# A transformer block's kernel: nine-row FFN bias, value bias row before the last weighted sum, and a sixth key tile turned into values

## The chip, the cores and the metric

One Trainium2 chip, 8 cores. Each core computes two of the sixteen batch rows with the same program; the cores don't talk to each other. The time is device microseconds of the slowest core, 114.85 us before the change (median of 3 runs, 114.49 to 115.55).

## The reference

x is (16, 64, 512), ctx is (16, 1601, 512), all float32. Cut to what is computed:

```python
x = x + cross_attention(layernorm(x), ctx, ctx)       # one head of width 512, 1601 keys, softmax over keys
x = x + latent_attention(layernorm(x))                # 16 heads of 32, q and k through 32x32 maps, rotary, causal, l2o, c_proj
def bitlinear(x, W, b):                               # W in {-1, 0, 1} times its mean absolute value
    w_scale = clip(mean(abs(W)), EPS)
    Wq = clip(round(W / w_scale), -1, 1) * w_scale
    x_scale = clip(max(abs(x), axis=-1), EPS)
    xq = clip(round(x * 127 / x_scale), -128, 127) * x_scale / 127
    return xq @ Wq.T + b
x = x + bitlinear(gelu(bitlinear(layernorm(x), W1, b1)), W2, b2)   # 512 -> 2048 -> 512
```

## The kernel before

The program is written engine by engine in `build`: a list of instructions for SyncE (SP, all large loads), GpSimd (POOL), TensorE (PE), ScalarE (ACT) and VectorE (DVE), each worked off in order, with semaphores between them. Nothing reorders anything: an instruction that waits holds up all that stand behind it on its engine. A core's 128 rows (2 batch rows of 64 tokens) are the partitions.

*Cross-attention.* The query is first multiplied by Wq and Wk, so that ctx, laid out with features on partitions (key_area), can be scored without a key projection. The 1601 keys are 13 tiles of up to 128 in four chunks (4, 3, 3, 3 tiles). `score(c)` makes the scores of a chunk (L387), VectorE takes the row maximum (L843 to L847), ScalarE the exponentials (L674, L678), `turn_probs` transposes them (L409), ScalarE copies them out, `mix_values` sums values with these weights (L428), VectorE adds to acc (L860, L869). Values are ctx again with keys on partitions (val_area). TURNED_TILES = 5: the first five tiles are not loaded a second time but made from key_area by `turn_keys` (L400), four transposes for each tile and batch row (a "unit", numbered 0 to 9) into one of three PSUM banks (TURN_BANKS), which ScalarE (even units) and VectorE (odd) copy to val_area. The other tiles are loaded (vals_in). The order on TensorE is: value bias row (`spread_row("bv")`, L369), score(0), turn_keys(0), score(1), turn_probs(0), turn_keys(1), score(2), turn_probs(1), mix(0), score(3), turn_probs(2), mix(1), turn_probs(3), mix(2), mix(3). Wv is applied to the sum afterwards (L473); GpSimd has meanwhile added bv to x (xb, L309), VectorE makes x1 (L918) and its moments (L830).

*Latent attention.* Products with c_attn's three parts (L495, L335), block-diagonal maps (`blocks`, six 128x128 tables loaded whole), rotary tables (`rope`), a mask added through TensorE (L484). The query's last map (L529, L530) gets its offset on ScalarE (qf_t, L745), in whose list three absolute sums of W1 strips (L696) stand ahead. Then scores (L546), softmax, output maps, c_proj (L596), x2 (L1009) and its moments.

*FFN.* W1 and W2 come in four strips each into the memory of keys and values, once these are used up. Their mean absolute values are taken by ScalarE (L696) and, for strip 2 of W2, by VectorE (L1004). GpSimd divides and rounds the strips to int16 (L304; strip 0 of W2 is ScalarE's, L785), VectorE clamps them to -1..1 in bf16 (L881). x2 is quantised on VectorE (L1014 to L1026). The first product (L625) has 16 matmuls of 512 columns. Its bias b1 lies spread over all 128 partitions (b1_row, a load of 1024 KB): for column groups 0 and 1 VectorE adds it to the result (L1045) ahead of the gelu, for groups 2 and 3 TensorE multiplies it with a diagonal of inverse scales into the same bank first (L606). Then maximum (L1049), quantisation, transposes (L633), second product (L648) and the last sum (L1078).

`keep_warm` (L363) issues matmuls with no use of their result.

## Time and profile before

| | before |
|---|---|
| median of 3 runs | 114.85 us |
| the profiled execution | 115.88 us |
| span of its slowest core (2) | 114.3 us |
| spans of all cores | 110.4 to 114.3 us |
| TensorE busy | 102.7 us (90%) |
| VectorE, ScalarE, GpSimd busy | 49.0, 44.5, 22.1 us |
| moved by DMA | 28.79 MB, mean 252 GB/s |
| chain that ended last | PE 63%, DMA 14%, DVE 8% |

A row of the timeline is: start in us, us it lasts, engine, line, operation, out<-in with forms, how many, and in brackets how long the engine had idled and what released it. Neighbouring instructions of one form are merged, and a matmul in float32 counts as two passes, except a transpose. Matmuls overlap by their fill time, so the difference of two starts tells more than a length. PEclk is the clock granted to TensorE in tenths of 2.4 GHz.

### The profile page before, as it was taken

The page shows a single profiled execution, that of the slowest core. Times are in us where ns is not written, and L with a number is a line of the kernel's source. Part 1 is how long each engine was busy: PE and PEld are TensorE (multiplying, and loading weights), DVE is VectorE, ACT ScalarE, POOL GpSimd, SP SyncE. Part 2 cuts the span into 40 slices and gives each one's busy share as a digit, 9 for nine tenths or more (in the row PEclk, how much of TensorE's full clock was granted, in tenths as well). Part 3 has the DMA queues.
Part 4 walks back from the last instruction along what each step waited for, and adds up shares of the span by engine and source line. Part 5 has one row for each costly group of instructions (what it writes and reads, how often), then busy time and mean ns, then how long its engine had stood idle before and what let it go on. Part 6 is the DMA issues. An engine that isn't in the chain of part 4 may idle for free.

```text
span 114.3 us, 2148 instructions; the slowest of 8 cores (110.4 to 114.3 us)
## 1 busy us (share of the span) xinstructions
PE 102.7 (90%) x738; PEld 72.0 (63%) x739; DVE 49.0 (43%) x124; ACT 44.5 (39%) x79; POOL 22.1 (19%) x22
## 2 busy tenths in 40 slices
PE   3998999799999999999979999599899569999790
PEld 3997984167543443364459986498775569459680
DVE  0320200067234243331540268179461978288932
ACT  1320013046062115001230265897879342594640
POOL 6100001300000000000042000000999051297000
PEclk9999999999999999999999999999999976999999
DMA  1799999999999999999999999999999400000002
GB/s 55 171 265 302 327 344 292 366 343 333 325 346 321 363 337 252 303 405 337 327 327 361 338 310 330 341 338 338 335 321 332 172 17 0 0 6 0 0 0 92
DMA packets 5439, 28.79 MB, mean 252 GB/s; under 512 B 739, under 2 KB 1379, under 8 KB 2998
## 3 DMA queue, kind: packets, MB, share of 16 engines
q1 hardware_dynamic: 5280, 28.65, 75.8%
q8 instruction: 6, 0.10, 0.4%
q14 instruction: 3, 0.02, 0.1%
q10 hardware_dynamic: 150, 0.02, 0.1%
HBM read 28.40 MB, written 0.26 MB: 251 GB/s over the span
## 4 chain that ended last, share of the span: by engine, by line
PE 63%; DMA 14%; DVE 8%; issue 6%; SPq 3%; ACT 2%; POOL 0%; DVEq 0%; ACTq 0%; POOLq 0%
DMA key_area<-in_keys 14%; PE psum L428 10%; PE psum L387 8%; PE psum L335 6%; PE psum L363 6%; PE psum L400 4%; SPq L234 3%; PE psum L495 3%; PE psum L473 3%; PE psum L596 3%; PE psum L648 3%; PE psum L330 2%; PE psum L409 2%; PE psum L606 2%; DVE small L1049 2%
## 5 line engine op out<-in xcount | busy, mean ns | idle before, releaser
L363 PE MATMUL psum<-ones 128*128 128x128 f32 x128 | 20.4, 322 | 4.0 <-DVE small L833 2.1
L363 PEld LDWEIGHTS psum<-ones 128*128 128x128 f32 x128 | 19.5, 235 | 6.2 <-issue 5.9
L387 PE MATMUL psum<-key_area,v_t 128*64 128x384 f32 (+2 forms) x64 | 11.8, 505 | 0.8 <-DMA key_area<-in_keys 0.8
L304 POOL TENSOR_SCALAR key_area<-key_area,small 128x2048 int16<-128x2048 f32 x4 | 8.8, 2208 | 19.1 <-DVE small L984 19.1
L696 ACT ACTIVATE key_area<-key_area 128x2048 bf16<-128x2048 f32 x4 | 7.6, 1910 | 7.2 <-DMA key_area<-in_w 7.2
L298 POOL TENSOR_TENSOR small<-small 128x1 f32<-128x1 f32 x3 | 1.8, 585 | 43.4 <-DVE small L833 43.4
L387 PEld LDWEIGHTS psum<-key_area,v_t 128*64 128x64 f32 x64 | 4.3, 136 | 7.3 <-issue 6.6
L696 ACT ACTIVATE val_area<-val_area 128x1024 bf16<-128x1024 f32 (+1 forms) x5 | 6.1, 1225 | 3.7 <-DMA val_area<-in_w 3.4
L843 DVE TENSOR_REDUCE small<-psum 128x1 f32<-128x384 f32 (+2 forms) x4 | 2.3, 574 | 11.0 <-PE psum L387 11.0
L304 POOL TENSOR_SCALAR val_area<-val_area,small 128x2048 int16<-128x2048 f32 x3 | 5.9, 1972 | 4.4 <-DVE small L1037 4.4
L657 ACT ACTIVATE turned<-psum 128x256 f32<-128x256 f32 x6 | 2.0, 382 | 11.6 <-PE psum L330 11.6
L428 PE MATMUL psum<-val_area,probs_t_even 128*64 128x512 f32 x28 | 6.4, 600 | 0.0
L428 PE MATMUL psum<-val_area,probs_t_odd 128*64 128x512 f32 (+1 forms) x24 | 5.5, 597 | 0.0
L400 PE MATMUL psum<-ident,key_area 128*128 128x128 f32 x40 | 5.3, 276 | 0.1
L400 PEld LDWEIGHTS psum<-ident,key_area 128*128 128x128 f32 x40 | 4.3, 141 | 1.5 <-issue 1.5
L657 ACT ACTIVATE val_area<-psum 128x512 f32<-128x512 f32 x5 | 3.0, 596 | 5.2 <-PE psum L400 5.2
L869 DVE SCALAR_TENSOR_TENSOR acc<-acc,small,psum 128x512 f32<-128x512 f32 (+1 forms) x4 | 2.4, 613 | 5.6 <-PE psum L428 5.6
L674 ACT ACTIVATE probs_odd<-psum,small 128x384 f32<-128x384 f32 (+1 forms) x2 | 1.1, 555 | 9.2 <-DVE small L847 9.2
L648 PE MATMUL psum<-val_area,weight_a 128*128 128x256 bf16 x32 | 4.1, 272 | 0.4 <-ACT weight_a L657 0.4
L335 PEld LDWEIGHTS psum<-turned,ca_v 128*128 128x128 f32 x32 | 3.8, 192 | 0.5 <-issue 0.5
L335 PEld LDWEIGHTS psum<-turned,weight_b 128*128 128x128 f32 x32 | 3.8, 192 | 0.5 <-issue 0.5
L657 ACT ACTIVATE v_t<-psum 128x256 f32<-128x256 f32 x2 | 0.8, 383 | 8.3 <-PE psum L355 8.3
(173 smaller groups left out, 174.3 us busy)
## 6 DMA issues: line engine op xcount, KB each, us to landing
key_area<-in_w SPq DMA_DIRECT2D x4, 1024.0 KB, 27.0
val_area<-in_w SPq DMA_DIRECT2D x4, 1024.0 KB, 33.8
key_area<-in_keys SPq DMA_DIRECT2D x4, 768.0 KB, 19.6
key_area<-in_keys SPq DMA_DIRECT2D x2, 1024.0 KB, 14.8
val_area<-in_vals SPq DMA_DIRECT2D x2, 1024.0 KB, 30.5
val_area<-in_vals SPq DMA_DIRECT2D x1, 1536.0 KB, 32.0
key_area<-in_keys SPq DMA_DIRECT2D x2, 642.0 KB, 24.2
weight_a<-in_wq SPq DMA_DIRECT2D x2, 512.0 KB, 7.6
```

Of the source, the lines that this page charges most:

```text
L234: sp.dma_start(dst, src).then_inc(sem(signal), 16)
L304: nc.gpsimd.tensor_scalar(whole[n][:, at], raw[n][:, at], w_inv[n], 0.0, ALU.mult, ALU.add).then_inc(sem(f"whole{n}"), 1)
L335: mm = nc.tensor.matmul(bank, lhs(n), rhs(n), start=(n == 0), stop=(n == k - 1))
L363: nc.tensor.matmul(bank[:, 0:P], of[:, :], of[:, :], start=True, stop=True)
L387: mm = nc.tensor.matmul(banks[c % 2][b * T:(b + 1) * T, 0:KEYS[c]], v_t[:, kc, b * T:(b + 1) * T], key(c, kc, b), start=(kc == 0), stop=(k ...
L400: mm = nc.tensor.transpose(bank[0:r, kc * P:(kc + 1) * P], key(c, kc, b)[:, at:at + r], ident[:, :])
L428: mm = nc.tensor.matmul(pv_bank(c)[b * T:(b + 1) * T, :], probs_t[c % 2][0:r, n, b * T:(b + 1) * T], vals[0:r, t, b, :], start=(n == 0), s ...
L473: mm = nc.tensor.matmul(banks[X1_BANK], y_t[:, k, :], wv_t[:, k, :], start=(k == 0), stop=(k == KC - 1))
L495: return nc.tensor.matmul(banks[QT_BANKS[m // 2]][:, at:at + P], ca_q[:, k, m * P:(m + 1) * P], x1n_t[:, k, :], start=(k == 0 and m % 2 == ...
L648: mm = nc.tensor.matmul(banks[FFN_BANKS[h]][:, r], hq_t[:, k, :], w2_t[:, k, r], start=(k == 0), stop=(k == FC - 1))
L657: return nc.scalar.activation(to, at, ACT.Copy)
L696: nc.scalar.activation(tern[n][:, 0:width], raw[n][:, at:at + width], ACT.Abs, accum_out=abs_sum[n][:, part:part + 1]).then_inc(sem(f"abs{ ...
```

## The change

1. The value bias row moves on TensorE from ahead of the first scores to between mix(2) and mix(3), and its copy on ScalarE behind the last copy of turned weights.
2. TURNED_TILES is 6: chunk 1 has four units (8 to 11) instead of two; 512 KB of values less are loaded. Of the first three units, six of twelve transposes stand ahead of the wait for the second half of chunk 0's keys.
3. Wv's product and c_proj's are made in halves of 256 columns into two banks, with one semaphore step for each, and x1 and x2 with their statistics follow half by half.
4. Blocks, rope and mask come as one table of 448 columns. GpSimd zeroes the blocks at the start and copies the 32x32 squares in, rope and mask are read with repeated columns.
5. b1 is loaded to nine partitions (72 KB, on ScalarE's queue). GpSimd splits it in three bf16 parts; the inverse scale of each row (`rate`) is split likewise, transposed to nine rows, and one matmul over nine rows adds b1 over the scale at the end of each column group. All four groups go straight from PSUM to the gelu; the last is halved. L606 and L1045 go, as does scale_diag.
6. The query offset is VectorE's. ScalarE's order has att_exp(0) ahead of vt_out(1).
7. VectorE's absolute sum takes strip 1 of W2, ScalarE's strip 2. All four W2 strips are GpSimd's, and the addition of b2 follows them.
8. Fillers: 6 + 6 + 6 after c_proj instead of 9 + 6 + 6; 6, a wait for h_rs, and 4 behind the first FFN product instead of 16.

```diff
-TURNED_TILES = 5
+TURNED_TILES = 6
+PARTS = 3
...
+            def b1_part(less, left):
+
+                nc.gpsimd.tensor_copy(b1_parts[:, :], b1_rest[:, :]).then_inc(sem("b1_rounded"), 1)
+                pool.wait_ge(sem("b1_rounded"), left)
+                nc.gpsimd.tensor_scalar(b1_high, b1_parts[:, :], given(less)[0:PARTS * PARTS, :], 0.0, ALU.mult, ALU.add).then_inc(sem("b1_high"), 1)
+                pool.wait_ge(sem("b1_high"), left)
+                nc.gpsimd.tensor_tensor(b1_rest[:, :], b1_rest[:, :], b1_high, ALU.add).then_inc(sem("b1_rest"), 1)
+                pool.wait_ge(sem("b1_rest"), left)
+
+            pool.wait_ge(sem("cols_in"), 16)
+            pool.wait_ge(sem("b1_in"), 16)
+            b1_part("less_first", 1)
+            b1_part("less_second", 2)
+            nc.gpsimd.tensor_copy(b1_parts[:, :], b1_rest[:, :]).then_inc(sem("b1_parts"), 1)
...
+            for g in range(GH):
+                r = slice(g * HD, (g + 1) * HD)
+                nc.gpsimd.tensor_copy(blocks[r, :, r], narrow[r, :, :]).then_inc(sem("blocks"), 1)
+                pool.wait_ge(sem("blocks"), g + 1)
...
+            nc.gpsimd.tensor_scalar(rate_part, ln[2]["var"], ln[2]["rstd"], w_inv[0], ALU.mult, ALU.mult).then_inc(sem("rate_part"), 1)
+            pool.wait_ge(sem("rate_part"), 1)
+            pool.wait_ge(sem("x_rs"), 1)
+            nc.gpsimd.tensor_tensor(rate, x_rs, rate_part, ALU.mult).then_inc(sem("rate"), 1)
...
+            for part in range(KC):
+                weight_whole(1, part)
...
+                    if (c, h) != (0, 1):
+                        pe.wait_ge(sem(f"keys_in{c}{h}"), 16)
                     if c == 0:
                         pe.wait_ge(sem("qk_out"), h + 1)
+                        if h == 1:
+                            for u in range(len(TURN_BANKS)):
+                                turn_unit(u, (0, 1))
+                            pe.wait_ge(sem("keys_in01"), 16)
...
+                    if u < len(TURN_BANKS):
+                        turn_unit(u, (2, 3)).then_inc(sem("turn"), 1)
+                        continue
+                    before = u - len(TURN_BANKS)
+                    pe.wait_ge(sem("vals_act" if on_act(before) else "vals_dve"), before // 2 + 1)
+                    turn_unit(u, range(KC)).then_inc(sem("turn"), 1)
...
-            pe.wait_ge(sem("rows_in"), 16)
-            spread_row("bv")
-
             score(0)
-            pe.wait_ge(sem("row_out"), 1)
...
+            pe.wait_ge(sem("rows_in"), 16)
+            pe.wait_ge(sem("vals_act"), (len(turn_units) + 1) // 2)
+            pe.wait_ge(sem("vals_dve"), len(turn_units) // 2)
+            spread_row("bv")
...
+                    mm = nc.tensor.matmul(banks[X1_BANKS[h]][:, 0:D // 2], y_t[:, k, :], wv_t[:, k, r], start=(k == 0), stop=(k == KC - 1))
+                mm.then_inc(sem("wv"), 1)
...
+            pe.wait_ge(sem("rate_parts"), 1)
+            nc.tensor.transpose(banks[RATE_BANK].bitcast(BF16)[0:PARTS * PARTS, 0:P], rate_parts[:, :], ident_b[:, :]).then_inc(sem("rate_turn"), 1)
...
+            for n, r in enumerate(hid_cols):
+                bank = banks[HID_BANKS[n]][:, 0:r.stop - r.start]
                 for k in range(KC):
-                    mm = nc.tensor.matmul(banks[HID_BANKS[n]], xq_t[:, k, :], w1_t[:, k, n * D:(n + 1) * D],
-                                          start=(n < 2 and k == 0), stop=(k == KC - 1))
-                mm.then_inc(sem("hid"), 1)
+                    nc.tensor.matmul(bank, xq_t[:, k, :], w1_t[:, k, r], start=(k == 0), stop=False)
+                if n == 0:
+                    pe.wait_ge(sem("rate_rows"), 1)
+                nc.tensor.matmul(bank, rate_rows[:, :], b1_parts[:, r], start=False, stop=True).then_inc(sem("hid"), 1)
...
-            act.wait_ge(sem("qf"), 1)
-            nc.scalar.activation(flat(qf_t), banks[QF_BANK], ACT.Identity, bias=given("wqkb")).then_inc(sem("qf_out"), 1)
...
+            dve.wait_ge(sem("qf"), 1)
+            vec.tensor_scalar(flat(qf_t), banks[QF_BANK], given("wqkb"), None, ALU.add).then_inc(sem("qf_out"), 1)
...
-            dve.wait_ge(sem("w2_in2"), 16)
-            vec.tensor_reduce(abs_sum[1][:, 5:6], raw[1][:, 2 * F:3 * F], AX_X, ALU.add, apply_absolute_value=True).then_inc(sem("abs1_dve"), 1)
+            dve.wait_ge(sem("w2_in1"), 16)
+            vec.tensor_reduce(abs_sum[1][:, 5:6], raw[1][:, F:2 * F], AX_X, ALU.add, apply_absolute_value=True).then_inc(sem("abs1_dve"), 1)
...
+            def x2_half(h):
+                dve.wait_ge(sem("cp"), h + 1)
+                r = slice(h * D // 2, (h + 1) * D // 2)
+                return marked(vec.tensor_tensor(x2[:, r], banks[CP_BANKS[h]][:, 0:D // 2], x2[:, r], ALU.add))
```

On TensorE, the end of turn_probs(0), the units of chunk 1 and the start of score(2); before:

```order
L409 MATMUL psum<-ident,probs_even 128x128 x3
L400 MATMUL psum<-ident,key_area 128x128 [waits vals_dve]
L400 MATMUL psum<-ident,key_area 128x128 x3
L400 MATMUL psum<-ident,key_area 128x128 [waits vals_act]
L400 MATMUL psum<-ident,key_area 128x128 x3
L387 MATMUL psum<-key_area,v_t 64x384 [waits exp,keys_in20]
L387 MATMUL psum<-key_area,v_t 64x384 x3
```

and now:

```order
L467 MATMUL psum<-ident,probs_even 128x128 x3
L430 MATMUL psum<-ident,key_area 128x128 [waits vals_dve]
L430 MATMUL psum<-ident,key_area 128x128 x3
L430 MATMUL psum<-ident,key_area 128x128 [waits vals_act]
L430 MATMUL psum<-ident,key_area 128x128 x3
L430 MATMUL psum<-ident,key_area 128x128 [waits vals_dve]
L430 MATMUL psum<-ident,key_area 128x128 x3
L430 MATMUL psum<-ident,key_area 128x128 [waits vals_act]
L430 MATMUL psum<-ident,key_area 128x128 x3
L448 MATMUL psum<-key_area,v_t 64x384 [waits exp,keys_in20]
L448 MATMUL psum<-key_area,v_t 64x384 x3
```

Two units (8 transposes) have been put in, and the last of the four waits for ScalarE's copy of the first (vals_act). The scores of chunk 2 stand behind it.

On ScalarE, of the change, from the exponentials of chunk 1 to those of chunk 2; val_area<-psum is the copy of a unit:

```order
L733 ACTIVATE probs_odd,small<-psum,small 128x384 [waits e_bias]
L737 ACTIVATE small<-small 128x1
L716 ACTIVATE probs_t_even<-psum 128x512 [waits pt]
L716 ACTIVATE val_area<-psum 128x512 [waits turn] x2
L733 ACTIVATE probs_even,small<-psum,small 128x384 [waits e_bias,pt]
```

The copies of units 8 and 10 stand behind the exponentials, alpha and the copy of turned weights of chunk 0, as the single one did before.

On VectorE, from the clamps of W1 to the subtraction of x2's mean; before:

```order
L881 TENSOR_SCALAR key_area<-key_area 128x2048 [waits whole0] x2
L1004 TENSOR_REDUCE small<-val_area 128x1 [waits w2_in2]
L1009 TENSOR_TENSOR x<-psum,x 128x256 [waits x1b,cp]
L1009 TENSOR_TENSOR x<-psum,x 128x256
L830 BN_STATS small<-x 128x6 [waits dve_step] x2
L832 BN_AGGR small<-small 128x2 [waits dve_step]
L833 TENSOR_SCALAR small<-small 128x1 [waits dve_step]
L1011 TENSOR_SCALAR xn<-x,small 128x512
```

and now:

```order
L933 TENSOR_SCALAR key_area<-key_area 128x2048 [waits whole0] x2
L1057 TENSOR_REDUCE small<-val_area 128x1 [waits w2_in1]
L1063 TENSOR_TENSOR x<-psum,x 128x256 [waits x1b,cp]
L884 BN_STATS small<-x 128x6 [waits dve_step]
L1063 TENSOR_TENSOR x<-psum,x 128x256 [waits cp]
L884 BN_STATS small<-x 128x6 [waits dve_step]
L886 BN_AGGR small<-small 128x2 [waits dve_step]
L887 TENSOR_SCALAR small<-small 128x1 [waits dve_step]
L1067 TENSOR_SCALAR xn<-x,small 128x512
```

The absolute sum (val_area) waits for strip 1 instead of 2, and the halves of x2 are parted, each with a wait for its half of c_proj (cp).

## Rows read from the trace of the kernel before

**Rows 1.** Span of a core in us and its mean granted TensorE clock

```profile
core 1: 112.4 us, clock 1.000
core 2: 114.3 us, clock 0.985
...
core 5: 113.0 us, clock 0.985
```

**Rows 2.** Page, 40 slices: granted TensorE clock in tenths, and GB/s moved

```profile
PEclk9999999999999999999999999999999976999999
...
GB/s 55 171 265 302 327 344 292 366 343 333 325 346 321 363 337 252 303 405 337 327 327 361 338 310 330 341 338 338 335 321 332 172 17 0 0 6 0 0 0 92
```

**Rows 3.** Timeline of core 2, all engines, 17 to 34 us

```profile
17.78 1.11 PE L369 MATMUL psum<-rows,ident 128*128 128x512 f32 x2
...
19.72 1.26 POOL L309 TENSOR_TENSOR xb<-x,bv_row 128x512 f32<-128x512 f32 x1 [13.87 <-ACT bv_row L657]
...
21.56 1.94 PE L387 MATMUL psum<-key_area,v_t 128*64 128x512 f32 x8 [0.81 <-DMA key_area<-in_keys]
...
23.43 4.35 PE L400 MATMUL psum<-ident,key_area 128*128 128x128 f32 x32
...
24.86 1.49 DVE L853 COPY val_area<-psum 128x512 f32<-128x512 f32 x2
...
31.90 2.80 PE L387 MATMUL psum<-key_area,v_t 128*64 128x384 f32 x16
...
33.42 0.59 ACT L657 ACTIVATE val_area<-psum 128x512 f32<-128x512 f32 x1
```

**Rows 4.** Timeline of core 2, VectorE at the moments of x1

```profile
56.41 0.74 DVE L830 BATCH_NORM_STATS2 small<-x 128x6 f32<-128x256 f32 x2
```

**Rows 5.** Timeline of core 2, all engines, 71 to 105 us

```profile
71.70 1.05 PE L335 MATMUL psum<-turned,ca_v 128*128 128x128 f32 x8
...
74.03 1.05 PE L546 MATMUL psum<-acc,qf_t 32*64 32x64 f32 x64 [1.27 <-ACT qf_t L745]
...
79.81 8.76 POOL L304 TENSOR_SCALAR key_area<-key_area,small 128x2048 int16<-128x2048 f32 x4 [19.13 <-DVE small L984]
...
83.33 1.53 DVE L881 TENSOR_SCALAR key_area<-key_area 128x2048 bf16<-128x2048 int16 x2
...
84.61 3.67 PE L596 MATMUL psum<-cp_t,q_t 128*128 128x512 f32 x8
...
88.10 2.29 DVE L1004 TENSOR_REDUCE small<-val_area 128x1 f32<-128x2048 f32 x1 [3.23 <-DMA val_area<-in_w]
...
90.30 0.75 DVE L1009 TENSOR_TENSOR x<-psum,x 128x256 f32<-128x256 f32 x2
...
92.13 0.15 DVE L833 TENSOR_SCALAR small<-small 128x1 f32<-128x1 f32 x1
...
92.42 4.54 PE L363 MATMUL psum<-ones 128*128 128x128 f32 x24 [2.13 <-DVE small L833]
92.43 0.65 POOL L298 TENSOR_TENSOR small<-small 128x1 f32<-128x1 f32 x1 [3.86 <-DVE small L833]
...
93.24 0.19 POOL L319 TENSOR_SCALAR small<-small 128x1 f32<-128x1 f32 x1 [0.17 <-POOL small L298]
...
99.12 2.00 ACT L785 ACTIVATE val_area<-val_area,small 128x2048 int16<-128x2048 f32 x1 [0.38 <-DVE small L1037]
99.20 5.87 POOL L304 TENSOR_SCALAR val_area<-val_area,small 128x2048 int16<-128x2048 f32 x3 [4.41 <-DVE small L1037]
99.24 3.40 PE L625 MATMUL psum<-key_area,xq_t 128*128 128x512 bf16 x15
...
102.60 1.87 DVE L1049 TENSOR_REDUCE small<-wv_area 128x1 f32<-128x512 f32 x3 [0.17 <-ACT wv_area L789]
```

**Rows 6.** Chain that ended last, core 2 (start, us, what)

```profile
44.61 5.30 PE psum L428 x24
```

**Rows 7.** The same chain in core 1

```profile
92.00 2.92 PE psum L363 x24
```

More of the change, by code:

```diff
@@ L227, in on_act @@
             return u % 2 == 0
+        hid_cols = [slice(n * D, (n + 1) * D) for n in range(KC - 1)] + [slice(F - D, F - D // 2), slice(F - D // 2, F)]
         program = stack.enter_context(nc.Block())
@@ L256, in _ @@
             load(wv_area[:, :], wv_in, "wv_in")
-            load(blocks[:, :, :], blocks_in, "blocks_in")
-            load(rope[:, :, :], rope_in, "rope_in")
-            load(mask[:, :], mask_in, "mask_in")
+            load(tables[:, :], tables_in, "tables_in")
             sp.wait_ge(sem("q"), 2)
```

222 lines of the change are left out of this document (106 added, 116 removed).

## Prediction

> **What bounds the kernel now.** I read the spans and clocks of all cores first: the time is that of the slowest core, core 2 with 114.3 us, while core 1, whose clock never fell, has 112.4 [rows 1]. The whole profiled execution took 115.88 us, so 1.58 us lie around core 2's span. The page's slices come next: TensorE runs at full clock except in one slice (7 tenths), and the memory system moves 300 to 370 GB/s until slice 32 and nearly nothing after it [rows 2]. So two resources are full until about 92 us, and which of them sets the end must be read wait by wait.
>
> The timeline says it. From 21.56 us, where TensorE waits 0.81 us for a key transfer, to the last weighted sum, which ends at 49.91, the chain holds TensorE's work in a row [rows 3, 6]. After it the transfers decide twice. ScalarE's absolute sum of a W1 strip came late, so the query offset queued behind it came late, and TensorE stood 1.27 us before L546; and VectorE waited 3.23 us for strip 2 of W2, then took 2.29 us for its absolute sum (L1004), while c_proj's product, whose last matmul ends at about 88.3 us, lay finished in PSUM; L1009 began at 90.30 [rows 5]. The tail is a chain of small steps over VectorE, GpSimd, TensorE and ScalarE, with filler matmuls (L363) between them. In core 2 TensorE came out of a 2.13 us wait with its clock at half: 24 fillers took 4.54 us [rows 5], in core 1 2.92 us [rows 7]. That is 1.62 us.
>
> **The change, part by part** (core 2; plus is later).
>
> *Value bias row.* L369 (two passes of one product, about 0.43 us each: 0.86) leaves the place before the first scores. It bought nothing there, since L387 stood 0.81 us for keys right behind it [rows 3]. It comes back before the last weighted sum, in the stretch without a wait: **+0.86**.
>
> *Six transposes early.* Six transposes of the first three key units (two of four each) run ahead of the wait for keys, 6 x 0.131 us (4.18 us for 32, the end of L400 being cut at L387 [rows 3]) = 0.79 us. But the fifth unit needs the bank of unit 1, which VectorE empties only after the row maximum of chunk 0: L853 starts at 24.86 and lasts 0.75. So unit 4 starts at about 25.7 as before, and the stage ends at about 27.8 as before. I take **0** (bounds: 0 to -0.8).
>
> *Sixth turned tile.* Eight more transposes: 8 x 0.131 = +1.05. Worse is their place. Chunk 1 now has four units (8 to 11) for three banks, so unit 11 needs what ScalarE empties for unit 8. ScalarE has the second exponentials, alpha and the copy of turned weights ahead of it and begins that copy at 33.42, for 0.59 [rows 3]. The first three units would be done at 31.10 + 3 x 0.53 = 32.7; the fourth can start at 34.05 and ends at 34.6, where the scores of chunk 2 began at 31.90 to 31.97. Behind the waiting transpose stand all the scores, turned weights and sums, and nothing behind has slack: **+2.6** (bounds: +1.05 without the wait, +2.7). The 512 KB not loaded don't pay here, as no value transfer is waited for in core 2.
>
> *Wv in halves.* The second half of x1 and its statistics no longer follow the first half in a row. One bn_stats of 256 and one half sum (0.74 for the pair [rows 4], pieces of 0.4) come off, less about 0.1 because TensorE's mask products now end just as the rows are ready: **-0.4** (0 to -0.6).
>
> *Small tables.* Blocks, rope and mask arrive as 224 KB instead of 704, the FFN bias as 72 KB instead of 1024; with the tile 1.99 MB go, at 330 GB/s [rows 2] about 6 us of transfer for the last W2 strip and 3 us for the W1 strips. GpSimd builds the blocks and the three bf16 parts of the bias. Its seven passes over 2048 elements cost between 1.97 (L304 [rows 5]) and 4 x 1.26 = 5.0 (L309 [rows 3]) each: 14 to 35 us, nearer 20, from about 10 us on. Its next duty is xb at about 51 us and SyncE reaches the load that waits for it at about 31 with some 27 us of transfers queued; **0**. Without that cover it would cost what GpSimd ran past 51.
>
> *Query offset on VectorE.* VectorE is free at about 72.05, a 512-column read of PSUM costs it about 0.75 (L853 [rows 3]), so L546 can start at 72.95 instead of 74.03 [rows 5]: **-1.1**. With transfers 3 us earlier the old order would have gained the same, so the two reasons are not added. w_rate gone from VectorE: -0.15.
>
> *Absolute sum of strip 1, c_proj in halves.* Strip 1 lands well before it is wanted. GpSimd's weights (8.76 us for four [rows 5]) start 1.8 us later than before; the second is there at about 86.0, its clamp costs 0.77, the reduction 2.3: VectorE is free at 89.1. c_proj's halves end at 88.2 and 90.0. So the first half of x2 and its statistics are done by 90.0 and only the second follows: the variance comes 1.7 us after the product instead of 92.29 - 88.3 = 4.0 [rows 5]: **-2.3** (0 to -2.4; the cover is 0.2 us thin).
>
> *Quantisation and first FFN product.* From the variance to L625 it was 99.24 - 92.29 = 6.95 us, 5.35 without the half clock. Three small steps leave VectorE's chain (x_q is ready 0.4 earlier), both 0.86 us bias products leave TensorE. Then the last clamp of W1 (0.69 each [rows 5]) sets the start, at about variance + 4.45, or GpSimd's rate chain does: five small steps between 0.19 (L319) and 0.65 (L298) each [rows 5] plus 0.1 for each hand-over give variance + 3.5 to + 5.2. I take + 4.75: **-0.6**, and **-1.6** for the half clock, because the fillers no longer follow a wait of 2.1 us but one of about 0.2.
>
> *Nine-row bias.* A product over nine rows costs like one over 128; five matmuls for each column group instead of four, 0.22 each (L625). ScalarE now takes the results straight from PSUM, without L1045's step and without its 2.00 us weight strip ahead of them. From the start of L625 to the last maximum (102.60 + 1.87) it was 5.2 us [rows 5]; now 4.3 of matmuls, 0.45 for half a gelu, 0.5 for half a maximum: **+0.05**. GpSimd's four W2 strips end at start + 9.4, wanted at + 10.5, and the moved addition of b2 at + 10.7 to + 11.5, wanted at + 12.0: hidden, narrowly. The fourth strip moved from ScalarE takes GpSimd 1.97 against 2.00 us [rows 5]. The Trainium skill, "GPSIMD Engine Reference", Elementwise, makes GpSimd the wrong engine for elementwise work, about twice VectorE's time; by that rule carried over to the strips, the fourth would cost about 2 us more, the addition of b2 would end after its need, and the sum would be 1 to 2 us higher. The row speaks against it for one input.
>
> Sum: 0.86 + 2.6 - 0.4 - 1.1 - 0.15 - 2.3 - 0.6 - 1.6 + 0.05 = **-2.6 us**, so core 2 has a span of 111.7 and the execution 113.2. Core 1, without clock term and with a shorter wait of L1009, loses about 1.2 of its 112.4. The profiled execution was 1.03 us above the median of the runs shown (114.85); from the median, if it holds no half clock in the deciding core, only the part without the 1.6 would be due: 113.8. Its lowest run (114.49) is already above core 2 without a clock drop (112.7 + 1.58 = 114.3), so drops are common in it. I take **113.4 us**.
>
> **Rivals.**
> 1. *The clock falls at the new wait.* TensorE will stand about 1.4 us before unit 11 and 0.7 before the second scores. Cores 2 and 5 show a mean clock of 0.985 [rows 1], a drop worth about 1.6 us; core 1 kept full clock through the same places. One drop in the deciding core gives 113.4 + 1.6 = 115.0: no measurable change. Chance 0.2. The Trainium skill, "TensorE: Matmul & The Clock Gate", HAM oscillation, says that a kernel whose waits interrupt TensorE pays for a restart at half clock each time; core 2's half clock behind its 2.13 us wait agrees, core 1's full clock does not.
> 2. *Slower: the clock falls at unit 11 and stays down.* The stretch from 34.6 to 53.4 is TensorE's work alone, and each us at half clock costs 0.5. Over 5.2 us at half clock ends above 116.0; twice core 2's 3.3 us gives 116.6. For it: nothing covers that stretch. Against: the one drop seen lasted 1.62 x 2 = 3.3 us, and dense matmuls follow. Chance 0.12.
> 3. *GpSimd is late.* The rate chain at 0.65 a step and strips at 2.9 instead of 1.97 when VectorE clamps beside them (the four W1 strips took 8.76, not 4 x 1.97 [rows 5]): the first FFN product at variance + 5.2 and the b2 addition 0.3 past need; 114.1. Chance 0.13.
> 4. *The sixth tile doesn't stall*, because ScalarE's copy comes sooner or the early transposes pull the stage forward by their 0.79: 113.4 - 1.4 = 112.0. Against it is the order on ScalarE. Chance 0.1.
> 5. The forecast: 0.45.
>
> **Numbers.** One per cent (1.15 us) is about what a measurement of this kernel can tell from no change. Faster, below 113.70: nearly all of rival 4 and most of the forecast (its own range is 112.6 to 114.2), 0.52. Same: rivals 1 and 3 and the rest of the forecast, 0.36. Slower: rival 2, 0.12. The range runs from rival 4 to a little above rival 1: 111.9 to 115.3.
>
> **What would show it.** Right: TensorE idle 1.3 to 1.5 us before the last four transposes of chunk 1, released by ScalarE; the last weighted sum ending at about 53.4; the attention products (L546 before) waiting for VectorE, not ScalarE; x2's first half before the product ends; no wait for a W2 transfer on VectorE; a first FFN product 4.5 to 5.2 us after the variance. Wrong: no wait at unit 11, a variance more than 2.5 us after c_proj, GpSimd ending its W2 strips after TensorE asks for them, or half clock in the deciding core.

## The result, and the profile after

The changed kernel takes 118.48 us (median of 4 runs, 118.04 to 119.6), the kernel before beside it 114.92 us (median of 4, 114.49 to 115.55). The ratio is 1.034, with a 95% interval from 1.028 to 1.039: slower by 3.4%. 113.4 us had been forecast, and at most 115.3. In some executions of most kernels a pair of cores ran at a mean granted clock of 0.83 to 0.92 (in all six of the kernel with b2 ahead of the strips), so the medians here and below are over all executions, and the ratios leave the disturbed ones out.

| | after |
|---|---|
| the profiled execution | 118.04 us |
| span of its slowest core (3) | 116.5 us |
| TensorE busy | 101.6 us (87%) |
| VectorE, ScalarE, GpSimd busy | 50.6, 43.2, 46.9 us |
| moved by DMA | 26.81 MB, mean 230 GB/s |
| chain that ended last | PE 63%, DMA 14%, DVE 7% |

Spans and mean granted clock of all cores after; [rows 1] has the same of before:

```profile
core 0: 115.4 us, clock 0.985
core 1: 114.8 us, clock 1.000
core 2: 115.3 us, clock 1.000
core 3: 116.5 us, clock 0.985
core 4: 115.7 us, clock 0.985
core 5: 116.2 us, clock 0.985
core 6: 115.6 us, clock 0.985
core 7: 114.6 us, clock 1.000
```

Core 1, without a drop of the clock in either kernel, went from 112.4 to 114.8: 2.4 us are no matter of the clock. The page's slices of core 3 show where the clock fell, between 105 and 111 us:

```profile
PEclk9999999999999999999999999999999999998599
```

Core 2 kept its clock, so its timeline is read beside [rows 3 to 6]. The place of the sixth tile, then the middle:

```profile
33.95 0.63 PE L430 MATMUL psum<-ident,key_area 128*128 128x128 f32 x4 [1.76 <-ACT val_area L716]
...
86.75 3.69 PE L658 MATMUL psum<-cp_t,q_t 128*128 128x256 f32 x16
87.05 2.27 DVE L1057 TENSOR_REDUCE small<-val_area 128x1 f32<-128x2048 f32 x1
...
90.55 0.42 DVE L1063 TENSOR_TENSOR x<-psum,x 128x256 f32<-128x256 f32 x1 [0.36 <-PE psum L658]
...
92.29 0.15 DVE L887 TENSOR_SCALAR small<-small 128x1 f32<-128x1 f32 x1 [0.47 <-DVE small L886]
```

TensorE waits 1.76 us before the last four transposes of chunk 1 (1.3 to 1.5 had been forecast), and the scores behind them start at 34.51, 2.61 us later than before (2.6 forecast). VectorE no longer waits for W2: its absolute sum ran beside the c_proj product, and the variance comes 1.85 us behind the product's end instead of 3.83. Here, at 92.29 us, the changed kernel is only 0.16 us behind the old one, and its first FFN product starts at 97.17. The row of L625 in [rows 5] starts at 99.24 and counts 15 of 16 matmuls, which start 0.22 us apart. From the first to the last start it is 3.02 us in core 2 and 3.24 in the cores where all 16 are recorded, so it is the first record that is missing: L625 started at about 99.02, and the changed kernel is **1.85 us ahead**. Fifteen microseconds later its last step starts 0.97 us behind. The timeline of core 2 in these:

```profile
97.53 7.83 POOL L310 TENSOR_SCALAR val_area<-val_area,small 128x2048 int16<-128x2048 f32 x4 [0.84 <-DVE small L1088]
98.13 0.38 PE L684 MATMUL psum<-b_parts,rate_rows 9*128 9x512 bf16 x1
...
98.45 1.04 PE L681 MATMUL psum<-key_area,xq_t 128*128 128x512 bf16 x4
...
99.73 1.04 PE L681 MATMUL psum<-key_area,xq_t 128*128 128x512 bf16 x4
...
101.97 1.01 DVE L1093 TENSOR_REDUCE small<-wv_area 128x1 f32<-128x512 f32 x2 [0.60 <-ACT wv_area L847]
...
103.27 0.42 DVE L1093 TENSOR_REDUCE small<-wv_area 128x1 f32<-128x256 f32 x1 [0.28 <-ACT wv_area L847]
...
104.40 2.63 DVE L1099 TENSOR_SCALAR weight_a<-wv_area,small 128x512 int16<-128x512 f32 x2
...
105.32 1.43 POOL L372 TENSOR_TENSOR x<-x,b_row 128x512 f32<-128x512 f32 x1
106.95 0.48 DVE L1106 TENSOR_SCALAR weight_a<-weight_a 128x512 bf16<-128x512 int16 x2
...
107.38 0.61 PE L690 MATMUL psum<-ident_b,weight_a 128*128 128x128 bf16 x8 [1.62 <-DVE weight_a L1106]
```

The same two steps in the kernel before, core 2:

```profile
105.18 0.87 DVE L1060 TENSOR_SCALAR weight_a<-wv_area,small 128x512 int16<-128x512 f32 x2
...
106.40 0.61 PE L633 MATMUL psum<-ident_b,weight_a 128*128 128x128 bf16 x8 [0.19 <-DVE weight_a L1067]
```

Two places give the lead away. A column group now comes every 1.28 us (98.45, 99.73) instead of every 0.86 (four matmuls 0.22 us apart), so the last maximum ends at 103.69, 6.52 us behind the first product, where it was 5.45 (104.47 less 99.02). And VectorE's two scalings (L1099) last 2.63 us, where L1060 took 0.87. No wait is printed, since the instructions themselves are long. Beside them GpSimd works, until 105.36 on the strips and until 106.75 on the addition of b2, and each scaling ends 0.3 us after one of these (105.63, 107.03). The reductions L1093, which also run beside the strips, keep the 0.69 us of [rows 5].

The third part shows in core 3, whose timeline is the same up to the transposes:

```profile
107.38 1.01 PE L690 MATMUL psum<-ident_b,weight_a 128*128 128x128 bf16 x8 [1.61 <-DVE weight_a L1106]
...
108.58 1.86 PE L707 MATMUL psum<-val_area,weight_a 128*128 128x256 bf16 x8 [0.20 <-ACT weight_a L716]
...
113.43 0.92 DVE L1117 SCALAR_TENSOR_TENSOR x<-psum,small,x 128x256 f32<-128x256 f32 x2 [3.06 <-PE psum L707]
```

Behind the wait of 1.61 us eight transposes take 1.01 instead of 0.61 us and eight products 1.86 instead of 1.03: the granted clock fell to half, 1.2 GHz. The last step is 1.15 us later than core 2's. So it was in cores 0, 3, 4, 5 and 6; cores 1, 2 and 7 waited as long and kept 2.4 GHz.

### The profile page after: what moved, and what is told of

It reads as the page before. It is cut to its first block, busy times and chain, and to the rows that moved or that the text cites. A ratio compares the mean times of both kernels' runs of the same rounds, so it can differ in the third digit from the quotient of the medians.

```text
span 116.5 us, 2220 instructions; the slowest of 8 cores (114.6 to 116.5 us)
## 1 busy us (share of the span) xinstructions
PE 101.6 (87%) x751; PEld 71.7 (62%) x751; DVE 50.6 (43%) x122; ACT 43.2 (37%) x80; POOL 46.9 (40%) x41
## 2 busy tenths in 40 slices
DMA packets 5026, 26.81 MB, mean 230 GB/s; under 512 B 700, under 2 KB 1212, under 8 KB 2831
## 4 chain that ended last, share of the span: by engine, by line
PE 63%; DMA 14%; DVE 7%; issue 6%; SPq 3%; ACT 3%; POOL 1%; DVEq 0%; ACTq 0%; POOLq 0%
DMA key_area<-in_keys 14%; PE psum L486 10%; PE psum L448 8%; PE psum L383 6%; PE psum L707 4%; PE psum L681 3%; PE psum L430 3%; PE psum L555 3%; PE psum L658 3%; PE psum L533 3%; SPq L242 3%; PE psum L417 2%; PE psum L411 2%; PE psum L467 2%; PE psum L378 2%
## 5 line engine op out<-in xcount | busy, mean ns | idle before, releaser
L411 PE MATMUL psum<-ones 128*128 128x128 f32 x110 | 16.1, 297 | 3.2 <-POOL ones L295 1.9
L411 PEld LDWEIGHTS psum<-ones 128*128 128x128 f32 x110 | 14.8, 209 | 5.1 <-issue 4.8
L332 POOL TENSOR_TENSOR xb<-x,bv_row 128x512 f32<-128x512 f32 x1 | 1.3, 1269 | 21.9 <-ACT bv_row L716 21.9
L321 POOL TENSOR_TENSOR ca_v<-ca_v,cp_t 9x2048 f32<-9x2048 f32 x2 | 9.0, 4518 | 0.3
L430 PE MATMUL psum<-ident,key_area 128*128 128x128 f32 x48 | 6.6, 277 | 2.5 <-ACT val_area L716 2.2
L430 PEld LDWEIGHTS psum<-ident,key_area 128*128 128x128 f32 x48 | 5.2, 141 | 4.9 <-issue 4.9
L310 POOL TENSOR_SCALAR val_area<-val_area,small 128x2048 int16<-128x2048 f32 x4 | 7.8, 1972 | 0.8 <-DVE small L1088 0.8
L304 POOL TENSOR_TENSOR small<-small 128x1 f32<-128x1 f32 x3 | 1.8, 592 | 10.0 <-DVE small L887 10.0
L317 POOL CAST b_parts<-ca_v 9x2048 bf16<-9x2048 f32 x2 | 3.8, 1880 | 4.5 <-DMA ca_v<-in_b 4.4
L907 DVE COPY val_area<-psum 128x512 f32<-128x512 f32 x6 | 4.0, 689 | 3.2 <-PE psum L430 3.2
L707 PE MATMUL psum<-val_area,weight_a 128*128 128x256 bf16 x32 | 4.9, 307 | 0.2 <-ACT weight_a L716 0.2
```

The lines of the kernel that those rows point to most:

```text
L310: nc.gpsimd.tensor_scalar(whole[n][:, at], raw[n][:, at], w_inv[n], 0.0, ALU.mult, ALU.add).then_inc(sem(f"whole{n}"), 1)
L317: nc.gpsimd.tensor_copy(b1_parts[:, :], b1_rest[:, :]).then_inc(sem("b1_rounded"), 1)
L321: nc.gpsimd.tensor_tensor(b1_rest[:, :], b1_rest[:, :], b1_high, ALU.add).then_inc(sem("b1_rest"), 1)
L411: nc.tensor.matmul(bank[:, 0:P], of[:, :], of[:, :], start=True, stop=True)
L430: mm = nc.tensor.transpose(banks[TURN_BANKS[u % len(TURN_BANKS)]][0:r, kc * P:(kc + 1) * P], key(chunk_of(t), kc, b)[:, at:at + r], ident[ ...
L707: mm = nc.tensor.matmul(banks[FFN_BANKS[h]][:, r], hq_t[:, k, :], w2_t[:, k, r], start=(k == 0), stop=(k == FC - 1))
```

## The experiments

The theory: **(A)** GpSimd's strips and its addition of b2 lock VectorE's scalings out, and the wait that this makes for TensorE lowers its clock. Rivals: the scalings are slow by themselves; the clock falls for another reason; the nine-row bias or the sixth tile is the larger part. A kernel is read by the lengths of its stages, from first start to first start of a line, since these hold still where whole spans move with the arrival of data. Medians over the eight cores, in us (for b2 ahead of the strips over the six that had full clock; the last column counts the cores in which the last stage was over 5.5):

| kernel | first scores to Wv's product | c_proj to x_q's transposes | first FFN product to its last start | to transposes | transposes to last product | at half clock |
|---|---|---|---|---|---|---|
| before | 32.6 | 11.2 | 3.2 | 4.1 | 5.0 | 0 |
| after | 37.2 | 8.7 | 4.9 | 5.3 | 6.1 | 5 |
| five tiles | 34.4 | 8.3 | 4.9 | 5.3 | 6.2 | 6 |
| bias row early | 36.8 | 8.7 | 4.9 | 5.3 | 6.2 | 5 |
| b2 ahead of strips | 37.1 | 8.7 | 4.9 | 4.6 | 5.0 | 0 of 6 |
| before, b2 behind strips | 33.5 | 10.3 | 3.2 | 5.2 | 5.0 | 0 |
| before, four strips | 32.8 | 10.8 | 3.2 | 5.9 | 5.6 | 4 |
| more fillers | 37.3 | 8.7 | 4.9 | 5.3 | 5.0 | 0 |
| no bias | 37.0 | 8.7 | 3.4 | 6.7 | 6.9 | 8 |
| strip on ScalarE, b2 ahead | 37.3 | 8.7 | 4.9 | 3.5 | 5.0 | 0 |
| the same, no bias | 37.0 | 8.7 | 3.4 | 4.3 | 5.0 | 0 |
| the same, five tiles, row early | 34.0 | 8.3 | 4.9 | 3.5 | 5.0 | 0 |
| the last, bias products together | 33.8 | 8.3 | 4.4 | 3.6 | 5.0 | 0 |

The runs were made on several chips; each ratio is against the kernel before on the same chip, whose medians lay between 114.8 and 117.9 us. The changed kernel ran on one chip only, so its 118.48 us and its 1.034 compare with the times and ratios of the others to 1 or 2% at best: the argument goes by the stages.

**One tile less.**

```diff
-TURNED_TILES = 6
+TURNED_TILES = 5
```

> The changed kernel with five turned tiles instead of six (the sixth is loaded again, 512 KB more), nothing else. My theory of the middle: the sixth tile costs 2.6 us (1.05 of transposes, the rest a wait of TensorE for ScalarE's copy of unit 8). Then TensorE has no wait of over 0.5 us between its transposes of chunk 1 and the scores of chunk 2, and the whole is 2.4 to 2.8 us shorter than the changed kernel's 118.5: about 115.9, still slower than the kernel before. Rival (the wait is taken back later, because the stages after it had slack or because a transfer of values now decides): less than 1.5 us shorter. In both, VectorE's quantisation (L1099) still takes over 2 us for two.

Measured: 116.48 us, ratio 0.996 (0.990 to 1.002). The first stage is 2.8 us shorter; the scalings still take 2.6 us in all cores. So the sixth tile costs what was forecast, 2.6 us, and a little more. The time is 2.0 us under the changed kernel's (2.4 to 2.8 expected); whether the tile alone makes the difference between "same" and "slower" can't be said across chips.

**The value bias row ahead of the second half of the first scores again, without the early transposes.**

```diff
-                            for u in range(len(TURN_BANKS)):
-                                turn_unit(u, (0, 1))
+                            pe.wait_ge(sem("rows_in"), 16)
+                            spread_row("bv")
```

> The changed kernel with the value bias row back before the second half of the first scores, into another bank, and without the six early transposes. If the row's place costs what the trace shows (1.05 us between the last two weighted sums) and the early transposes bring nothing, it is 0.9 to 1.1 us shorter than 118.5: about 117.5. Rival: the early transposes were worth their 0.8 us, then the gain is 0.0 to 0.3.

Measured: 120.56 us, ratio 1.037 (1.014 to 1.061). Four cores say what the row is worth: in cores 4 to 7 the stage takes 36.0 to 36.3 us instead of 37.1 to 37.3. In the others something else happened. Timeline of core 1 (L332 is GpSimd's addition of the value bias row, L893 a step of VectorE's row maximum, L710 ScalarE's copy), then a window of core 3, whose columns are the stretch, its length, busy time of TensorE, its weight loads, VectorE, ScalarE and GpSimd, then granted clock, DMA share and GB/s:

```profile
31.24 1.27 POOL L332 TENSOR_TENSOR xb<-x,bv_row 128x512 f32<-128x512 f32 x1 [0.27 <-POOL b_parts L328]
31.39 1.13 DVE L893 TENSOR_TENSOR small<-small 128x1 f32<-128x1 f32 x1
...
35.23 0.71 PE L430 MATMUL psum<-ident,key_area 128*128 128x128 f32 x4 [2.72 <-ACT val_area L710]
```

```profile
34.00:38.00 4.00, 4.00 (x16) 1.37 (x14) 0.65 (x1) 0.00 (x0) 0.00 (x0) 0.60 1.06 353
```

At the sixth tile's wait TensorE stood 2.83, 2.72, 2.21 and 2.35 us in cores 0 to 3, and the clock fell behind it in the last three; cores 4 to 7 and all cores of the changed kernel stood 1.75 to 1.81 us and kept it. The longer wait is the lock again, in a second place. With the row early, GpSimd's L332 starts at 29 to 31 us instead of about 51. In cores 0 to 3 L893, a tensor_tensor of one element for each partition, starts beside it and takes 1.24, 1.13, 0.62 and 0.76 us instead of 0.16, and ends with it; the excess of 1.08, 0.97, 0.46 and 0.60 us, passed on through the exponentials to ScalarE's copy, is the whole difference of each wait from 1.75. In cores 4 to 7 the two don't meet and L893 takes 0.16. There the stage is about 1.1 us shorter, no less than the 1.05 us that the row takes, so the early transposes had brought nothing. So my first rival's drop occurred in a neighbour of the changed kernel, with the lock as its cause.

**The addition of b2 ahead of GpSimd's strips** (after), **and behind them** (before).

```diff
             for part in range(KC):
                 weight_whole(1, part)
-            pool.wait_ge(sem("row_out"), ROWS.index("b2") + 1)
-            pool.wait_ge(sem("x2n"), 1)
-            nc.gpsimd.tensor_tensor(x2[:, :], x2[:, :], b2_row[:, :], ALU.add).then_inc(sem("x2b"), 1)
```

> The changed kernel with GpSimd's addition of b2 ahead of the four W2 strips instead of behind them. Theory (VectorE's quantisation and GpSimd's work exclude each other while both read memory): L1099's two instructions no longer wait for the 1.43 us addition, but the last strip now ends 1.3 us later, at about 106.6 instead of 105.3, so only one block is left and the quantisation may gain little: 0 to 0.6 us, and the same half clock at the second product. Rival (only the two-input addition blocks, strips do not): L1099's two take about 0.9 us as before the change, and the time falls by 1.7 us or, with the clock drop gone, by 3: 115.5 to 116.8.

> The kernel before with only one edit: GpSimd's addition of b2 behind its three W2 strips. The strips end at about the start of VectorE's quantisation (L1060). If the addition excludes VectorE, L1060's two instructions take about 2.1 instead of 0.87 us and the kernel is 1.2 us slower, or up to 2.5 where the clock of TensorE falls in the longer wait: 116.1 to 117.4. If they don't exclude each other, no change (114.9).

Measured: 125.98 us for the first, without a ratio, and 121.81 us, ratio 1.012 (0.979 to 1.045), for the second; both times are undecided, and only the stages tell. Timeline of core 2 with b2 ahead, and of core 2 of the kernel before with b2 behind:

```profile
104.63 1.97 POOL L310 TENSOR_SCALAR val_area<-val_area,small 128x2048 int16<-128x2048 f32 x1
...
105.29 1.98 DVE L1099 TENSOR_SCALAR weight_a<-wv_area,small 128x512 int16<-128x512 f32 x2
...
107.62 0.61 PE L690 MATMUL psum<-ident_b,weight_a 128*128 128x128 bf16 x8 [0.97 <-DVE weight_a L1106]
```

```profile
104.03 1.95 DVE L1060 TENSOR_SCALAR weight_a<-wv_area,small 128x512 int16<-128x512 f32 x2
104.03 1.26 POOL L324 TENSOR_TENSOR x<-x,b_row 128x512 f32<-128x512 f32 x1
...
106.33 0.61 PE L633 MATMUL psum<-ident_b,weight_a 128*128 128x128 bf16 x8 [1.26 <-DVE weight_a L1067]
```

Without the addition the first scaling is locked out until the last strip ends (106.60) and the second takes 0.47 us: 0.65 us come back. I had expected the half clock to stay; TensorE now waits 0.97 us, and none of the six cores lost its clock. That strips alone lock VectorE out speaks against the rival that only the two-input addition does. In the kernel before, where scaling and addition now start in the same instant, the first scaling takes 1.55 us instead of 0.48, and ends 0.3 us behind the addition. One reordered instruction on another engine costs the scalings 1.08 us.

**Four strips on GpSimd, alone on the kernel before.**

```diff
-            for part in range(1, KC):
+            for part in range(KC):
                 weight_whole(1, part)
...
-            nc.scalar.activation(whole[1][:, 0:F], raw[1][:, 0:F], ACT.Copy, scale=w_inv[1]).then_inc(sem("whole1_act"), 1)
```

> The kernel before with one part of the change alone: strip 0 of W2 scaled by GpSimd too, so that GpSimd has four strips (7.83 us) behind the scale of W2 and ScalarE none. They would end 7.8 us behind their start, which comes with the first column group, 1.9 us behind the start of VectorE's first scaling (105.18 where the strips of the profile before began at 99.20). Theory A, the lock: VectorE's two scalings take together 0.95 us and up to 1.9 us more, from the last column group's last product to the first transpose 5.2 to 6.1 us instead of 4.1 to 4.2, and the time rises by 1.0 to 1.9 us, or more where the clock falls. My prediction's step (strips beside VectorE's scaling cost nothing): 4.1 to 4.2 us stay and the time with them, within 0.3 us or a little less, since ScalarE has 2.0 us less ahead of its GELUs.

Core 2:

```profile
96.25 7.81 POOL L304 TENSOR_SCALAR val_area<-val_area,small 128x2048 int16<-128x2048 f32 x4 [2.97 <-DVE small L1033]
...
102.07 2.66 DVE L1056 TENSOR_SCALAR weight_a<-wv_area,small 128x512 int16<-128x512 f32 x2
...
105.08 0.61 PE L633 MATMUL psum<-ident_b,weight_a 128*128 128x128 bf16 x8 [1.97 <-DVE weight_a L1063]
```

Measured: 118.75 us against 114.8, ratio 1.041 (1.022 to 1.059). 1.8 us more in the stage, as A has it, and the clock fell behind a wait of 1.81 to 1.98 us in four cores. So this part of the change brings as large a loss in the quantisation to the old kernel. The stage's 1.8 us and the 1.4 to 1.7 us that half clock costs in the last one make 3.2 to 3.5 of the 3.95 us between the medians; the five executions spread from 116.83 to 119.40 us, so that the slowdown is less sure than the stage.

**Five fillers more behind the scale of the quantisation.**

```diff
             pe.wait_ge(sem("h_rs"), 1)
-            keep_warm(4, banks[7])
+            keep_warm(9, banks[7])
```

> The changed kernel with nine instead of four filler products between the scale of the second quantisation and the transposes of its result, nothing else; five fillers more are 1.4 us (eight half products took 1.13 us), as long as TensorE idles there. Theory A, the 1.6 us wait of TensorE ahead of these transposes is what lowers its clock in the second FFN product: the granted clock stays 1.0 there in all eight cores, the product takes 4.9 to 5.1 us from the first transpose in every core (6.1 to 6.5 in five cores of the changed kernel), the quantisation keeps its 5.3 us from the last column group to the first transpose, and the time falls by 1.0 to 1.6 us. Rival B, the clock falls there for what TensorE does over the last columns and not for this wait: cores with half clock remain, the time stays within 0.5 us.

Measured: 118.31 us, ratio 1.021 (1.007 to 1.034), where the changed kernel has 118.48 and 1.034: the time does not tell the two apart. The stages do. TensorE now stands 0.50 us before the transposes, which come no sooner (5.3 us), and all eight cores keep their clock in the last stage. The columns ahead are the same, so it is the wait that lets the clock fall. In the five cores of the changed kernel that was worth 1.2 to 1.5 us each.

**The nine-row products left out** (b1 is not added).

```diff
-                    nc.tensor.matmul(bank, xq_t[:, k, :], w1_t[:, k, r], start=(k == 0), stop=False)
...
-                nc.tensor.matmul(bank, rate_rows[:, :], b1_parts[:, r], start=False, stop=True).then_inc(sem("hid"), 1)
+                    mm = nc.tensor.matmul(bank, xq_t[:, k, :], w1_t[:, k, r], start=(k == 0), stop=(k == KC - 1))
...
+                mm.then_inc(sem("hid"), 1)
```

> The changed kernel with the five nine-row products of the bias b1 left out (b1 is not added; the rates are still worked out and turned). Bias theory: each column group is shorter by 0.42 us, the last column group starts 1.5 to 1.7 us earlier behind the first. Theory A, GpSimd's strips and addition lock VectorE out until 105.3 to 106.8 us after the start: the quantisation is longer by what the columns are shorter, so that from the first column to the first transpose only 0 to 0.4 us of 10.2 us go, and the time stays within 0.6 us of the changed kernel. Rival B, VectorE is slow there by itself (each of its two scalings simply takes 1.3 us): the first transpose comes 1.3 to 1.6 us earlier, and the time falls by as much.

Core 2:

```profile
97.96 7.99 POOL L310 TENSOR_SCALAR val_area<-val_area,small 128x2048 int16<-128x2048 f32 x4 [0.84 <-DVE small L1088]
...
103.29 2.94 DVE L1099 TENSOR_SCALAR weight_a<-wv_area,small 128x512 int16<-128x512 f32 x2
105.92 1.42 POOL L372 TENSOR_TENSOR x<-x,b_row 128x512 f32<-128x512 f32 x1
106.15 1.54 DVE L1106 TENSOR_SCALAR weight_a<-weight_a 128x512 bf16<-128x512 int16 x2
...
107.64 1.01 PE L690 MATMUL psum<-ident_b,weight_a 128*128 128x128 bf16 x8 [2.99 <-DVE weight_a L1106]
```

The columns are 1.6 us shorter and the rest 1.4 us longer: the scalings start earlier and end as GpSimd ends, and the clamps L1106 behind them are locked out too: 2.94 us and 1.54 us. TensorE waits 2.99 us, the clock falls in all eight cores, and the kernel with less work takes 119.41 us, ratio 1.032 (1.018 to 1.045). GpSimd is held up too, where VectorE was first: its last strip takes 2.14 us instead of 1.98. The longer scalings are the plainest sign of the lock: two instructions of one form, slow by themselves, would not grow as they come sooner.

**Strip 0 on ScalarE again, b2 ahead of the strips; then the same without the bias products.**

```diff
+            nc.scalar.activation(whole[1][:, 0:F], raw[1][:, 0:F], ACT.Copy, scale=w_inv[1]).then_inc(sem("whole1_act"), 1)
             act.wait_ge(sem("x_sc"), 1)
```

> The changed kernel with strip 0 of W2 scaled by ScalarE again, ahead of its first GELU, and GpSimd's addition of b2 ahead of its three strips (1.43 + 5.87 us from 97.0: done by 104.3, where the scaling starts at 104.4). Theory A, the lock: VectorE's two scalings take 0.47 to 0.48 us each instead of 1.23 and 1.47, from the last column group to the first transpose 3.7 to 4.1 us instead of 5.3, TensorE waits under 0.4 us ahead of the transposes and keeps its clock in all cores (second product 4.9 to 5.1 us), the time falls by 2.5 to 3.3 us against the changed kernel. Rival C, the strip on ScalarE delays the GELUs and costs as much as it gives: the first transpose comes at the same time.

> The changed kernel with strip 0 of W2 on ScalarE and b2 added ahead of GpSimd's strips, and with the nine-row products left out (b1 is not added). Unlike under the long lock, the columns now set the end: the columns end 1.4 to 1.5 us earlier, and of this 0.6 to 0.9 us reach the first transpose (ScalarE, busy with strip 0 for 2.0 us and five GELUs for 2.8 us, ends 0.9 us earlier, and GpSimd's strips end 6.4 us behind the first column, where the scaling would start 6.1 us behind it). Time 0.5 to 1.0 us under the same kernel with the bias, which took 116.0 us. If the bias costs all it takes on TensorE: 1.4 us; if nothing: the first transpose stays within 0.2 us.

Core 2 of the first:

```profile
98.09 5.88 POOL L310 TENSOR_SCALAR val_area<-val_area,small 128x2048 int16<-128x2048 f32 x3
...
104.59 0.87 DVE L1104 TENSOR_SCALAR weight_a<-wv_area,small 128x512 int16<-128x512 f32 x2
...
105.81 0.61 PE L690 MATMUL psum<-ident_b,weight_a 128*128 128x128 bf16 x8
```

GpSimd is done at 103.97, ahead of the scalings, and they take 0.87 us again; no wait for the transposes, 1.8 us less in the stage, no core at half clock: 116.0 us, ratio 0.994 (0.989 to 1.000). That is 2.5 us under the changed kernel's time, as expected (2.5 to 3.3), but 3.9% under its ratio, some 4.5 us; the chips leave open which is nearer. Without the lock the bias has its price: from the first product to the transposes 7.6 instead of 8.4 us, so 0.8 of the 1.6 us of TensorE's work reach the path. The rest ends mainly at ScalarE, whose five GELUs there follow its strip without a pause, and 0.15 us in a remnant of the lock, as the scalings then start before GpSimd is done (1.02 instead of 0.87 us). The time, 115.18 us with a ratio of 0.990 (0.978 to 1.001), does not tell the two apart.

**Five tiles and the row early as well**, and once more beside the next.

> As the run before it, and also five key tiles turned and the value bias row back ahead of the scores. Parts add up: 2.9 us less for the sixth tile, 1.0 to 1.2 us less for the row, 1.7 us for the quantisation and 1.3 us for the clock: 111.5 to 112.8 us where the kernel before has 114.9, that is 2 to 3% faster than it; from the first score to the first row of the value product 32.8 to 33.4 us. If the parts share a wait (a transfer or the arrival of the keys takes back what the row frees): 113.5 us or more, and the product of the values starts 34 us or more behind the first score.

> The same kernel as the last (five tiles, value bias row ahead of the scores, strip 0 of W2 on ScalarE, b2 added ahead of GpSimd's strips), as the measure for the two runs beside it: 112.5 to 113.5 us, 2.3 to 3.3% faster than the kernel before.

Measured: 112.92 us, ratio 0.971 (0.967 to 0.976), and again 112.49 us, ratio 0.967 (0.960 to 0.975), where 111.5 to 112.8 us had been expected. This version beats the kernel before by some 3%, and the changed kernel's 118.48 us by more than 5 us. The first stage takes 34.0 to 34.1 us, not 33: with less work on TensorE the values come last in some cores, as in core 7,

```profile
48.37 2.80 PE L484 MATMUL psum<-val_area,probs_t_odd 128*64 128x512 f32 x12 [0.31 <-DMA val_area<-in_vals]
```

so that tile and row are not worth their sum; the row gave 0.3 to 0.4 us beside five tiles and 1.2 beside six (in the cores where the lock did not meet it). The lock at the row maximum is there again in most cores, up to 1.13 us instead of 0.16; what it costs beside five tiles is not separated.

**The five nine-row products one behind the other.**

```diff
+                for m, c in enumerate(hid_cols):
+                    mm = nc.tensor.matmul(banks[HID_BANKS[m]][:, 0:c.stop - c.start], rate_rows[:, :], b1_parts[:, c],
+                                          start=(m > 0), stop=(m == 0))
```

> As the run before it, with the five nine-row products issued one behind the other behind the first column group instead of one behind each group. Theory D, a nine-row product costs 0.21 us for its columns and 0.2 us more for the change of height before and behind it: eight of ten changes go, the last column group ends 0.5 to 0.8 us earlier behind the first, and the time falls by 0.4 to 0.7 us. Rival, the 0.42 us is the product itself (a small height is slow): the last column group ends at the same time, within 0.15 us.

Core 2:

```profile
95.41 1.03 PE L681 MATMUL psum<-b_parts,rate_rows 9*128 9x512 bf16 x5
96.38 2.77 PE L675 MATMUL psum<-key_area,xq_t 128*128 128x512 bf16 x16
```

Five in a row take 0.97 us from first start to the next product, not much over the 0.86 of 2048 columns at 0.22 us for 512. The last column group starts 0.5 us earlier by the median, and the fillers behind the columns 0.8 us earlier in core 2 (4.32 instead of 5.13 us), so theory D holds against its rival: half of a nine-row product's 0.42 us comes from standing between taller ones. Whether the height itself or the change of weights or of accumulation with it costs the time, no run separates. 0.5 us of it reach the transposes. The time, 113.68 us with a ratio of 0.970 (0.959 to 0.982), does not tell it from the run beside it.

## Why the prediction was wrong

By the steps of core 2, later being plus, forecast and measured:

| step | forecast | measured |
|---|---|---|
| to the last weighted sum's end (tile, row) | +3.46 | +3.8 |
| to the attention products (halves of Wv, query offset) | -1.5 | -1.53 |
| to c_proj's start | -0.15 | -0.13 |
| to the variance | -2.3 | -1.98 |
| to the first FFN product | -2.2 | -2.01 |
| to the last maximum (nine-row bias) | +0.05 | +1.07 |
| quantisation, to the transposes | 0 | +1.76 |
| to the last step | 0 | -0.01 |
| sum | -2.6 | +0.97 |

The prediction took 99.24 for the start of L625; with the missing record it is 99.02, and the two steps around it are counted from there.

- **The step that failed** is in the part on the nine-row bias: "GpSimd's four W2 strips end at start + 9.4, wanted at + 10.5, and the moved addition of b2 at + 10.7 to + 11.5, wanted at + 12.0: hidden, narrowly." GpSimd was sooner than that (start + 8.2 and + 9.6). I asked only when its results were wanted, not what its work does to the engine beside it: 1.76 us. The Trainium skill, "SBUF — State Buffer", Who interferes with whom, has VectorE and GpSimd take turns at a pair of ports: the first to start keeps it for its whole instruction, a tensor_scalar of VectorE in a two-port mode needs it, a tensor_reduce on this chip does not. The traces agree in both: L1099 and L1106 stretch, L1093 keeps 0.69 us.
- The same step cost the clock. Of the last stage I expected no drop, because I forecast no wait: 1.2 to 1.5 us more in five cores, and the slowest core is one of them (core 3, 1.2 us behind core 2). The prediction had named half clock in the deciding core as a sign of being wrong. More fillers and the version without the lock both take it away.
- **The second step that failed** is the size of the nine-row bias, "+0.05". "A product over nine rows costs like one over 128" had no row behind it: five products were counted by their columns (0.22 each), each of 512 columns takes 0.42 between taller ones, and my sum of "4.3 of matmuls" was 5.4 on the chip. By the runs 0.8 us of it are on the path once the lock is gone. Under the lock its removal gave 0.2: the 2.83 us of the two steps together are GpSimd's end, 106.75, whichever of them is shortened.
- The smaller misses, 0.34 us at tile and row, 0.32 at the variance and 0.2 at the first FFN product, are sizes: the row took 1.05 instead of 0.86 us, and the second half of x2 needed 1.85 instead of 1.7 us behind the product, where the 4.0 set against it were 3.83.
- Rival 3, GpSimd late, saw the right engine and the wrong effect. It read L304's 8.76 us for four strips beside clamps as a slower GpSimd beside VectorE. One of the four took 2.92 us, the one that ran beside VectorE's two clamps, and the other three 1.97 each; that GpSimd was locked out there, the same lock from the other side, is my reading now, and no run tests it. That row of [rows 5] was the warning. The rule of the Trainium skill, "GPSIMD Engine Reference", Elementwise, that GpSimd takes about twice VectorE's time for elementwise work, was carried over to the strips in the prediction; that is not what happened, the four strips took 1.96 us each, as before.
- Rivals 1 and 2, a drop at the sixth tile's wait, did not occur in any core of the changed kernel's profiled execution. A drop there came in three cores of the kernel with the row early, where the lock had made the wait longer.
- Right: the wait at unit 11, the gains in the middle, the half clock behind c_proj gone (it was there in cores 2 and 5; the 10.0 to 13.1 us from c_proj to x_q's transposes became 8.7 in every core), no wait for W2.

## What to carry to other kernels

Work moved to GpSimd to fill its idle time is not free beside VectorE: ask which instructions of VectorE it will overlap, and see that no long one runs when VectorE's short steps on the critical path begin. The sign in a profile is not a wait but an instruction longer than its equals, ending with GpSimd's or up to 0.3 us behind it; look for it before believing that shorter work elsewhere will help. It need not be a large one: a step over one element for each partition lengthened a wait of TensorE by up to 1.08 us. Where a long wait of TensorE can't be avoided, cover it with matmuls right up to its end: five of them here kept the full clock in all eight cores, where five had lost it and paid 1.2 to 1.5 us each.

## What I had not expected of the hardware

- One addition of 1.26 us on GpSimd, started in the same instant, made two scalings of together 0.87 us take 1.95. Another one of 1.27 us made a tensor_tensor over 128x1 elements take 1.24 instead of 0.16, while in core 5 of that run two tensor_scalars over 128x1 (0.21 us each) and a copy from PSUM (0.69) ran beside it at their usual length.
- The granted clock fell during or behind waits of TensorE as follows: 0.97 us, 0 of 6 cores; 1.11 to 1.27, 0 of 8; 1.57 to 1.62, 16 of 24 (in three kernels); 1.81 to 1.98, 4 of 8; 2.98 to 2.99, 8 of 8, all before the last transposes; and at the sixth tile 1.75 to 1.81 us, 0 of 12; 2.21 to 2.83, 3 of 4. The length of the wait alone does not decide. The Trainium skill, "TensorE: Matmul & The Clock Gate", HAM oscillation, describes a kernel in which the wait ahead of every tile is paid with a restart at half clock; the waits of 2.98 to 2.99 us agree, those of up to 1.27 us passed without one.
- Taking 1.6 us of matmuls away brought the last transposes only 0.2 us forward, and all eight cores then lost their clock: ratio 1.032 with an interval of 1.018 to 1.045, where the changed kernel has 1.034.
- A product over nine rows between products over 128 took 0.42 us for 512 columns, twice the 0.22 of one over 128 rows; five in a row took 0.97 us for 2048.
